# First attention of a four-stage transformer kernel: a pipeline one unit deeper, row work moved to GpSimd, and every eighth copy out of PSUM on ScalarE

**Profiler page.** One profiled execution on the slowest core, in us unless ns is written; L12 is line 12 of the kernel. 1 busy time (PEld: TensorE's weight loads), 2 busy tenths in 40 slices (PEclk: granted clock), 3 DMA queues, 4 the chain that ended last, 5 costly groups with the idle time before them and its releaser, 6 DMA issues.

```text
span 1020.5 us, 21437 instructions
## 1 busy us (share of the span) xinstructions
PE 902.8 (88%) x6695; PEld 711.5 (70%) x6695; DVE 742.6 (73%) x2630; ACT 648.3 (64%) x1877; POOL 478.6 (47%) x718
## 2 busy tenths in 40 slices
PE   3888999989998788889989999987989889889997
PEld 3667777767776567578856666774766666569987
DVE  4789999999999976465532322378887887876885
ACT  2778889899897752412213433236677777888874
POOL 2367777876776853237600020337142111037994
PEclk9699999999999899999989999989899999999999
DMA  8998987898789930612223232438654354114550
GB/s 189 222 199 171 195 208 172 195 192 196 176 180 175 281 115 1 220 65 104 78 77 96 93 124 70 101 67 172 128 101 65 56 146 68 33 38 140 186 187 31
DMA packets 106190, 135.53 MB, mean 133 GB/s; under 512 B 10272, under 2 KB 79840, under 8 KB 105952
## 3 DMA queue, kind: packets, MB, share of 16 engines
q1 hardware_dynamic: 96848, 119.88, 49.7%
q0 software_dynamic: 3072, 8.39, 2.8%
q10 hardware_dynamic: 6160, 5.90, 1.6%
HBM read 79.87 MB, written 16.52 MB: 94 GB/s over the span
## 4 chain that ended last, share of the span: by engine, by line
PE 39%; POOL 6%; DVE 6%; ACT 5%; issue 4%; DMA 1%; DVEq 0%; POOLq 0%; ACTq 0%
PE d_scores L901 7%; PE d_scores L805 6%; PE d_turned L817 4%; PE d_scores L1652 4%; PE d_summed L1589 4%; PE d_turned L917 3%; ACT p_Z L1845 3%; PE d_turned L1663 2%; POOL p_own L1543 2%; POOL p_wide L1543 2%; PE d_scores L1589 1%; DVE p_Z L2008 1%; PE d_scores L1640 1%; PE d_scores L909 1%; DVE x L1094 1%
## 5 line engine op out<-in xcount | busy, mean ns | idle before, releaser
L415 ACT ACTIVATE d_Z<-d_Z,d_small 128x256 f32<-128x256 f32 x512 | 253.5, 498 | 46.9 <-DVE d_small L501 46.2
L501 DVE CUSTOM_DVE_ANT_0 d_Z<-d_scores,d_bias 128x256 f32<-128x256 f32 x512 | 190.9, 409 | 6.1 <-PE d_scores L318 6.1
L241 POOL TENSOR_SCALAR d_second<-d_Z,d_small,minus_lambda 128x256 f32<-128x256 f32 x256 | 142.2, 565 | 32.8 <-PE d_turned L330 21.4
L328 PE MATMUL d_turned<-ident,d_Z 128*128 128x128 f32 x512 | 129.3, 292 | 0.0
L1845 ACT ACTIVATE p_Z<-p_Z,p_small 128x256 f32<-128x256 f32 x256 | 114.7, 500 | 21.6 <-DVE p_small L2008 21.1
L330 PE MATMUL d_turned<-ident,d_second 128*128 128x128 f32 x512 | 122.4, 278 | 0.0
L1652 PE MATMUL d_scores<-ident,p_Z 128*128 128x128 f32 x512 | 84.4, 288 | 28.6 <-ACT p_Z L1845 26.3
L318 PE MATMUL d_scores<-d_k_st,d_q_st 48*128 48x256 f32 x512 | 66.0, 338 | 43.0 <-DVE d_small L501 33.2
L805 PE MATMUL d_scores<-r_xT,r_Wup 128*128 128x512 f32 x384 | 94.3, 402 | 4.8 <-DVE r_xT L1067 4.8
L415 ACT ACTIVATION_READ_ACCUMULATOR d_Z<-d_Z,d_small 128x1 f32 x512 | 96.5, 189 | 0.0
L1652 PEld LDWEIGHTS d_scores<-ident,p_Z 128*128 128x128 f32 x512 | 54.8, 142 | 57.9 <-ACT p_Z L1845 37.3
(11 more groups left out here) (280 smaller groups left out, 2120.0 us busy)
## 6 DMA issues: line engine op xcount, KB each, us to landing
d_bias<-in_mask_full SPq DMA_DIRECT2D x64, 512.0 KB, 6.5
d_k_st<-d_k_src SPq DMA_DIRECT2D x96, 128.0 KB, 5.6
d_q_st<-d_q_src SPq DMA_DIRECT2D x96, 128.0 KB, 6.9
p_own_raw<-in_L_ffn_w SPq DMA_DIRECT2D x10, 1024.0 KB, 7.1
p_wide<-p_k_src SPq DMA_DIRECT2D x48, 128.0 KB, 4.5
p_wide<-p_q_src SPq DMA_DIRECT2D x48, 128.0 KB, 4.5
p_PT<-in_L_ffn_w SPq DMA_DIRECT2D x6, 1024.0 KB, 6.3
r_slots<-r_zeros SPq DMA_DIRECT2D x1, 4992.0 KB, 19.2
```

The costliest lines, as they stand in the source:

```text
L241: last = nc.gpsimd.tensor_scalar(second[:, v % 2, q, :], Z[:, v % 4, 1, q, :], coef[:, v % 4, q:q + 1], mem["minus_lambda"][:, v % H:v % H ...
L328: nc.tensor.matmul(out, Z[:, u % 4, 0, q, k * P:(k + 1) * P], ident[:], is_transpose=True, start=True, stop=False)
L415: last = nc.scalar.activation(Z[:, u % 4, m, q, :], Z[:, u % 4, m, q, :], ACT.Exp, bias=negmax[:, u % 4, m, q:q + 1], scale=-1.0, accum_ou ...
L501: nc.vector.tensor_tensor_reduce(Z[:, u % 4, m, q, :], psS[u % 2][m][:, q * S:(q + 1) * S], bias[:, u % MASKS, q, :], -1.0, FLT_MAX, ALU.a ...
```

**Timings so far.**

| | before |
|---|---|
| median of 3 runs | 1022.22 us |
| profiled execution, its own time | 1022.43 us |
| span of the profile | 1020.5 us |
| TensorE matmul busy | 902.8 us (88%) |
| VectorE busy | 742.6 us (73%) |
| ScalarE busy | 648.3 us (64%) |
| GpSimd busy | 478.6 us (47%) |

**Task.**

```python
q = (layernorm(x) @ W_q).reshape(8, 256, 16, 32)      # 16 heads, two queries of 16 each
k = (ctx @ W_k).reshape(8, 256, 16, 32)
v = (ctx @ W_v).reshape(8, 256, 16, 16)
s1 = q1 @ k1.T / 4 + mask                             # 256 x 256 for each head
s2 = q2 @ k2.T / 4 + mask
attn = softmax(s1) - lam[h] * softmax(s2)
out = attn @ v
out = out / sqrt(mean(out * out) + eps) * rms_scale * 0.2
x = x + tanh(g) * (out @ W_o)
```

**Modification.** The pipeline gets one step deeper: the copy of unit `v` is made in step `v + 4`, `Z` and the small tiles beside it get five buffers for four, `second` three for two, and the groups follow one step later. VectorE's reciprocal stands after all four score operations of a step instead of after the first two. `normalise` of the rows (all sequences but the first) and the product `ON` of the heads' norm are done by GpSimd. The copy of units 7, 15, 23, ... out of PSUM is done by ScalarE, after the exponentials of its step. Some tasks stand in other steps; the last sequence's output stands one step later.

```diff
-    COPY, WEIGH, LEAVE, SPREAD, GATHER = 3, 7, 7, 8, 9
-    TAIL = 30
+    COPY, WEIGH, LEAVE, SPREAD, GATHER = 4, 8, 8, 9, 10
+    TAIL, DEPTH, SHARE = 30, 5, 8
...
-    second = sb("second", [P, 2, ST, S])
+    second = sb("second", [P, 3, ST, S])
...
-    Z = sb("Z", [P, 4, 2, ST, S])
+    Z = sb("Z", [P, DEPTH, 2, ST, S])
...
+        last = (11, 13) if b == B else (12, 14)
...
-            (8, "K", 2 * b + 3, b + 1), (10, "oT", b - 1, b - 1), (12, "out", b - 1, b - 1),
-            (14, "Q", 2 * b + 3, b + 1)) if 0 <= of < B and 16 * b + i >= 0]
+            (8, "K", 2 * b + 3, b + 1), (10, "Q", 2 * b + 3, b + 1), (last[0], "oT", b - 1, b - 1),
+            (last[1], "out", b - 1, b - 1)) if 0 <= of < B and 16 * b + i >= 0]
...
     def norms(u, lag):
-        n, r = divmod(u - 13 - lag, HALF)
+        n, r = divmod(u - 14 - lag, HALF)
...
+    def wait_probs(eng, v):
+        wait(eng, probsT_ready, v + 1 - (v + 1) // SHARE)
+        wait(eng, lastT_ready, (v + 1) // SHARE)
...
# gpsimd
+        def normalise(b):
+            pool.wait_ge(rstd_ready, b + 1)
+            pool.wait_ge(filled, FILLED["xT", b - 1])
+            for q in range(ST):
+                last = nc.gpsimd.tensor_scalar(xn[:, q, :], X[:, 2 * b + q, :], mv[:, q, 0:1], rstd[:, q:q + 1],
+                                               ALU.subtract, ALU.mult)
+            last.then_inc(xn_ready, 1)
...
-                wait(pool, turned, v - 1)
+                wait(pool, turned, v - 2)
...
+            for n in norms(u, 4):
+                heads = slice(n % 2 * HALF, n % 2 * HALF + HALF)
+                pool.wait_ge(rms_ready, 2 * n + 2)
+                if n > 1:
+                    pool.wait_ge(filled, FILLED["oT", n // 2 - 1])
+                nc.gpsimd.tensor_tensor(ON[:, :, heads, :], O[:, :, heads, :],
+                                        rms[:, :, heads].unsqueeze(3).to_broadcast([P, ST, HALF, DH]), ALU.mult)\
+                    .then_inc(on_ready, 1)
-            if i == 10 and b + 2 < B:
+            if i == 11 and b + 2 < B:
+                root(b + 2)
+            if i == 12 and b + 2 < B:
                 split_ctx(b + 2)
             if i == 13 and b + 2 < B:
-                root(b + 2)
+                normalise(b + 2)
...
# tensor
         def turn(u):
             pe.wait_ge(scaled, u + 1)
-            wait(pe, probsT_ready, u - 1)
+            wait_probs(pe, u - 2)
...
# scalar
+            if 0 <= u - COPY < UNITS and (u - COPY + 1) % SHARE == 0:
+                v = u - COPY
+                act.wait_ge(turned, v + 1)
+                wait(act, head_summed, v // 4 - 1)
+                nc.scalar.activation(PT[:, v % 8].rearrange("p a b -> p (a b)"), psT[v % 2][:], ACT.Copy)\
+                    .then_inc(lastT_ready, 1)
...
# vector
-                wait(dve, turned, u - 3)
+                wait(dve, turned, u - DEPTH + 1)
...
-                    if m == 0 and u:
-                        recip(u - 1)
+                if u:
+                    recip(u - 1)
...
-            if i == 0 and b + 1 < B:
-                normalise(b + 1)
-            if i == 10 and b + 2 < B:
+            if i == 8 and b + 2 < B:
                 moments(b + 2)
...
-            for n in norms(u, 4):
-                heads = slice(n % 2 * HALF, n % 2 * HALF + HALF)
-                dve.wait_ge(rms_ready, 2 * n + 2)
-                if n > 1:
-                    dve.wait_ge(filled, FILLED["oT", n // 2 - 1])
-                nc.vector.tensor_tensor(ON[:, :, heads, :], O[:, :, heads, :],
-                                        rms[:, :, heads].unsqueeze(3).to_broadcast([P, ST, HALF, DH]), ALU.mult)\
-                    .then_inc(on_ready, 1)
-            if 0 <= u - COPY < UNITS:
+            if 0 <= u - COPY < UNITS and (u - COPY + 1) % SHARE:
```

More of the change, by code:

```diff
@@ L53, in differential @@
     Wo, OT = sb("Wo", [P, 2, DC, D], F32R), sb("OT", [P, 2, DC, S], F32R)
-    second = sb("second", [P, 2, ST, S])
+    second = sb("second", [P, 3, ST, S])
     O, sq, ON = sb("O", [P, ST, H, DH]), sb("sq", [P, ST, H, DH]), sb("ON", [P, ST, H, DH])
     oT = sb("oT", [P, S])
-    small = sb("small", [P, 5 * S])
+    small = sb("small", [P, 3 * S])
     rec = small[:, 0:64].rearrange("p (h m q) -> p h m q", h=H, m=2)
     ms, rms = (small[:, 64 + 32 * n:96 + 32 * n].rearrange("p (q h) -> p q h", q=ST) for n in range(2))
-    negmax, sums = (small[:, 128 + 16 * n:144 + 16 * n].rearrange("p (a m q) -> p a m q", a=4, m=2) for n in range(2))
-    coef = small[:, 160:168].rearrange("p (a q) -> p a q", a=4)
+    negmax, sums = (small[:, 188 + 20 * n:208 + 20 * n].rearrange("p (a m q) -> p a m q", a=DEPTH, m=2) for n in range(2))
+    coef = small[:, 228:238].rearrange("p (a q) -> p a q", a=DEPTH)
     stats = small[:, 168:180].rearrange("p (q k) -> p q k", q=ST)
@@ L90, in differential @@
     rec_ready, coef_ready, scaled = sem("rec_ready"), sem("coef_ready"), sem("scaled")
-    turned, probsT_ready, head_summed = sem("turned"), sem("probsT_ready"), sem("head_summed")
+    turned, head_summed = sem("turned"), sem("head_summed")
+    probsT_ready, lastT_ready = sem("probsT_ready"), sem("lastT_ready")
     oT_ready, group_turned, group_done = sem("oT_ready"), sem("group_turned"), sem("group_done")
@@ L227, in gpsimd @@
         root(1)
+        normalise(1)
         for u in range(1, UNITS + TAIL):
@@ L232, in gpsimd @@
                 pool.wait_ge(rec_ready, v + 1)
-                nc.gpsimd.tensor_tensor(coef[:, v % 4, :], rec[:, v % H, 1, :], sums[:, v % 4, 0, :], ALU.mult)\
+                nc.gpsimd.tensor_tensor(coef[:, v % DEPTH, :], rec[:, v % H, 1, :], sums[:, v % DEPTH, 0, :], ALU.mult)\
                     .then_inc(coef_ready, 1)
@@ L238, in gpsimd @@
                 pool.wait_ge(coef_ready, v + 1)
-                wait(pool, turned, v - 1)
+                wait(pool, turned, v - 2)
                 for q in range(ST):
-                    last = nc.gpsimd.tensor_scalar(second[:, v % 2, q, :], Z[:, v % 4, 1, q, :],
-                                                   coef[:, v % 4, q:q + 1], mem["minus_lambda"][:, v % H:v % H + 1],
+                    last = nc.gpsimd.tensor_scalar(second[:, v % 3, q, :], Z[:, v % DEPTH, 1, q, :],
+                                                   coef[:, v % DEPTH, q:q + 1], mem["minus_lambda"][:, v % H:v % H + 1],
                                                    ALU.mult, ALU.mult)
@@ L327, in turn @@
                     out = psT[u % 2][:, k * S + q * P:k * S + (q + 1) * P]
-                    nc.tensor.matmul(out, Z[:, u % 4, 0, q, k * P:(k + 1) * P], ident[:], is_transpose=True,
+                    nc.tensor.matmul(out, Z[:, u % DEPTH, 0, q, k * P:(k + 1) * P], ident[:], is_transpose=True,
                                      start=True, stop=False)
-                    last = nc.tensor.matmul(out, second[:, u % 2, q, k * P:(k + 1) * P], ident[:],
+                    last = nc.tensor.matmul(out, second[:, u % 3, q, k * P:(k + 1) * P], ident[:],
                                             is_transpose=True, start=False, stop=True)
@@ L334, in weigh @@
         def weigh(g):
-            pe.wait_ge(probsT_ready, 4 * g + 4)
+            wait_probs(pe, 4 * g + 3)
             pe.wait_ge(v_ready, g // 4 + 1)
@@ L414, in scalar @@
                         act.wait_ge(shifted, 4 * u + 2 * m + q + 1)
-                        last = nc.scalar.activation(Z[:, u % 4, m, q, :], Z[:, u % 4, m, q, :], ACT.Exp,
-                                                    bias=negmax[:, u % 4, m, q:q + 1], scale=-1.0,
-                                                    accum_out=sums[:, u % 4, m, q:q + 1])
+                        last = nc.scalar.activation(Z[:, u % DEPTH, m, q, :], Z[:, u % DEPTH, m, q, :], ACT.Exp,
+                                                    bias=negmax[:, u % DEPTH, m, q:q + 1], scale=-1.0,
+                                                    accum_out=sums[:, u % DEPTH, m, q:q + 1])
                 last.then_inc(exp_ready, 1)
+            if 0 <= u - COPY < UNITS and (u - COPY + 1) % SHARE == 0:
[4 more added lines that the diff above has]
+                    .then_inc(lastT_ready, 1)
             for name, k in tasks(u):
@@ L443, in moments, with normalise_first @@
             last.then_inc(stats_ready, 1)
[L445 to L448, removed]
+        def normalise_first():
+            dve.wait_ge(rstd_ready, 1)
             for q in range(ST):
-                last = nc.vector.tensor_scalar(xn[:, q, :], X[:, 2 * b + q, :], mv[:, q, 0:1], rstd[:, q:q + 1],
+                last = nc.vector.tensor_scalar(xn[:, q, :], X[:, q, :], mv[:, q, 0:1], rstd[:, q:q + 1],
                                                ALU.subtract, ALU.mult)
@@ L479, in recip @@
             dve.wait_ge(exp_ready, u + 1)
-            nc.vector.reciprocal(rec[:, u % H], sums[:, u % 4]).then_inc(rec_ready, 1)
+            nc.vector.reciprocal(rec[:, u % H], sums[:, u % DEPTH]).then_inc(rec_ready, 1)
         moments(0)
```

(14 more changed lines are left out.)

**Effect.** About level: a run takes 0.49% less time than it did.

The changed kernel took 1016.0 us (median of 5 runs, 1012.0 to 1016.8), the kernel before 1022.2 us; the ratio is 0.9951, with a 95% interval of 0.9930 to 0.9972. So the change saves about 0.5%, 5 to 6 us where 16 were forecast. The span of the profiled execution went from 1020.5 to 1014.5 us.

The account below looks back on a forecast made before the run. VectorE set the pace; after the change VectorE and ScalarE would share a floor 15 us under 180. Saving 17 us in steady units and losing some 2 at the end gives 15 to 16 us less: 1006 us, range 998 to 1016.

Parts of the forecast that it names:

- VectorE sets the pace before: First attention, kernel before: VectorE bounds the time, busy 58.2 and 59.1 us of 60, more than ScalarE, GpSimd or TensorE.
- 15.9 us of 180 leave VectorE: First attention: copies 5.9 us, norm product 3.7 with its wait 3.4, and row norm 2.9 leave VectorE, 15.9 us in all.
- 0.15 us a unit over 116 steady units, 17 us: First attention's steady state: each unit gets 0.15 us shorter, below the 0.21 us floor gain, 17 us over about 116 units.
- The DMA queues come closer to full: First attention: the DMA queues, 0.84 to 0.89 busy before, come closer to full; one reason for 0.15 us a unit.
- GpSimd gets about 2.4 us a sequence (four operations of about 0.6 us): GpSimd's added work: about 2.4 us a sequence, busy share from about 0.75 to 0.86, with a step more to be late in.
- The strongest way to end slower, GpSimd's work in neighbouring steps: GpSimd's powers, splits and products pile up, TensorE's turning waits in every sequence, time 1030 us; chance of slower 0.06.
- Some 2 us lost at the end of the pipeline: Pipeline's end, where TensorE waits for ScalarE's copy of the last unit: one more step of latency costs some 2 us.
- One copy in eight for ScalarE, 5.9 us from VectorE: First attention, per 180 us: 8.75 copies of 0.68 us leave VectorE, 5.9 us; ScalarE gets 5 us at 0.58 each.

**Why the prediction was wrong in size and right in direction.**

The main cause: GpSimd's new row norm stands in its loop directly ahead of the squares of the heads that VectorE needs one step later, and takes 2.44 us there. VectorE waits for it in six of eight sequences, 13.8 us in all, and that is most of what the change would have saved. With that one pair of instructions moved behind the squares, nothing else touched, the kernel took 1002.5 us where the changed kernel takes 1016.0 (0.9819 and 0.9951 of the kernel before, each on its own chip): 13.5 us from the place of 2.44 us of work a sequence.

- **VectorE sets the pace before: right.** It was busy 58.2 and 59.1 us of 60, and when it was relieved and let run, a sequence fell from 41.6 to 39.1 us.
- **15.9 us of 180 leave VectorE: roughly right as a size of work.** Its busy time from 120 to 300 us fell from 176.3 (59.06 + 58.20 + 59.08) to 166.1 us and its old wait of 3.4 us for the head norm went, 13.6 us in all; the rest fits the overlap of neighbouring instructions, which mean durations count twice (a copy of 0.68 us was followed after 0.59). But 13.0 us of idle time came back in the same stretch: 8.7 for the squares, 3.7 for turned probabilities, 0.6 for ScalarE. Of the 3.7, 1.5 stand where the granted clock was low or just back (0.50 from 245 to 248 us). With the row norm moved the wait for the squares was gone and the one for turned probabilities stayed, at 3.3 us.
- **0.15 us a unit over 116 steady units, 17 us: wrong for the changed kernel.** It holds only where GpSimd is in time. In three of the four middle sequences the changed kernel saves 0.2 us in 16 units, 0.01 a unit, and in the fourth, where TensorE's granted clock fell to 0.50 for 3 us, it loses 1.4. With the row norm moved it saves 2.5 us in 16, 0.16 a unit, and the kernel is 1.8% faster than before, near the 1.6% forecast. So the forecast's price of a unit was sound, and the changed kernel's sign came out right for another reason: in the profiled execution the 4.7 us by which it was ahead came from the first two and the last two sequences. That part was luck.
- **The DMA queues come closer to full: no limit.** Their busy share was 0.83 to 0.89 with the row norm moved and 0.84 to 0.89 before, and none of TensorE's or VectorE's waits from 120 to 300 us was for a transfer.
- **The step that failed: "GpSimd gets about 2.4 us a sequence (four operations of about 0.6 us) ... the deeper pipeline gives it a step more to be late in."** Both halves failed. The two operations of the row norm take 1.23 us each, so GpSimd gets 2 x 1.23 + 2 x 0.62 = 3.7 us. With a cheaper operation in their place, 555 ns and so about the size that was forecast, the kernel took 1006.8 us (0.9878 of before): of the 13.5 us, 7 to 9 come from this size, and the other 4 to 6 from the place. And the deeper pipeline gives slack to what passes through its buffers, `second` and `Z`. The squares don't: GpSimd makes them in step 14 and VectorE sums them in step 15, one step apart as before the change. In steps 12 to 14 GpSimd has 1.9 + 2.44 + 0.6 us of special work and `second` with its coefficient, about 1.4 us, three times: 9.1 us, where three steps of VectorE take about 7 us (in the sequence shown, from 225.7 to 233.0 us). A mean busy share of 0.75 or 0.86 over a sequence says nothing of three steps in a row. The split of the context is part of this: the change put it one step closer to the squares than it was. What that alone costs isn't shown, as no run puts it back.
- **The strongest way to end slower, GpSimd's work in neighbouring steps: the right mechanism, the wrong waiter and the wrong weight.** The pile-up happened, but it was VectorE's sum of squares that waited, not TensorE's turning, and it ate about two thirds of the gain instead of turning it round. The forecast had it as a rare bad end, and it came in every one of the six sequences that had a row norm on GpSimd.
- **Some 2 us lost at the end of the pipeline: not seen.** At the last reciprocal of the first attention the kernel after was 4.7 us ahead (364.4 against 369.1), at the end of the span 6.0.
- **One copy in eight for ScalarE, 5.9 us from VectorE: worth nothing in the changed kernel.** With all copies on VectorE the time was the same, 1016.4 us, as VectorE's waits took them up. With the wait for the squares removed as well, giving the share up cost about 0.3% (0.9849 against 0.9819 of before, two intervals that just touch). That ScalarE has room for it was right: its copy took 584 ns, where the forecast took 576 from ScalarE's copy of another tile of the same shape.

The deeper pipeline, the place of VectorE's reciprocal and the move of the head norm's product to GpSimd were in every run of the changed kernel, so what each of them is worth isn't shown.

The Trainium skill, page "GPSIMD Engine Reference", section "4.1 Engine selection", puts elementwise work on a tile on VectorE and calls GpSimd about two times slower with two inputs and roughly at line rate with one. The product of the head norm, two inputs, comes nearer to that: 624 ns on GpSimd against 416 on VectorE, 1.5 times. The row norm, one tile and two scalars for each partition, doesn't: 1230 ns against 406, three times, with a subtraction, and 555 with a multiplication in its place. Here the measurement decides.

**What to carry to other kernels.**

Before work is moved to an engine that is "free" by its mean busy share, lay its instructions out step by step at the place where they will stand, and find who needs the next thing that this engine makes: what stands ahead of it in an in-order loop delays it in full, and a deeper pipeline helps only what goes through the deepened buffers. Put work that is needed late (here, a row norm that is used four steps on) behind what is needed at once. When an engine was relieved and the time barely moved, look for the wait that came in the same stretch, and undo the parts one at a time: a part that costs nothing when undone is hidden behind that wait and may be worth something once the wait is gone.

**What the runs showed of the hardware.**

- GpSimd's operation on a 128x256 fp32 tile with two scalars for each partition takes 1230 ns as subtract and multiply, and 555 ns as two multiplications on the same tiles; on VectorE the subtract and multiply took 406 ns.
- ScalarE's copy of a 128x512 fp32 tile from PSUM took 584 ns, VectorE's 676.
